# A routed expert layer: shared gate halves moved into the routing, dense parts made early, paired additions, weights of one expert first

## What was changed

The gate half of shared unit 4 is issued inside `counts`, between the matmuls of the prefix sums and the wait for `before_ok`; the gate half of unit 5 is issued after `cumulate`, ahead of `slot_experts`; the up halves stay where the whole units were. The high and low parts of dense blocks 0 and 1 get a buffer of their own (`first_r`, its room taken from two routing tiles that now lie in `early`) and are made ahead of the loop, and both dense gate and up products are issued together after it. The additions of the first 3 planes are made on two token blocks at a time, and are spread over the dense blocks by the table `SUMS_AT`. SyncE loads the weights of the first expert alone, waits for the first two row blocks, and then loads the next three experts; ScalarE issues the first two row loads ahead of the splitting of the weights.

```diff
-        choice = sb("choice", [P, C, E])
+        choice, replaced = (early[:, n * C * E:(n + 1) * C * E].rearrange("p (c e) -> p c e", c=C) for n in range(2))
+        first_r = sb("first_r", [P, 2, 2, KB, P], fp32r)
...
+        SUMS_AT = [0, 0, 1, 3, 4, 6, 7, 9, PLANES_BESIDE * C // 2]
...
+        def all_parts(c):
+
+            if c < 2:
+                return first_r[:, c, 0, :, :], first_r[:, c, 1, :, :]
+            return r_hi[:, c % 2, :, :], r_lo[:, c % 2, :, :]
...
             experts = [used_expert(r) for r in range(3)]
-            for r in range(3):
-                load_gu(sp, experts[r], r)
+            load_gu(sp, experts[0], 0)
+            load_down(sp, experts[0], 0)
+            experts.append(used_expert(3))
             announce(gu_in, 0, 1, gu_there)
-            experts.append(used_expert(3))
-            load_down(sp, experts[0], 0)
+            for f in range(2):
+                sp.wait_ge(row_in[f], 16)
+            load_gu(sp, experts[1], 1)
+            load_down(sp, experts[1], 1)
+            announce(d_in, 0, 1, down_there)
+            load_gu(sp, experts[2], 2)
             announce(gu_in, 1, 1, gu_there)
+            load_down(sp, experts[2], 2)
             load_gu(sp, experts[3], 3)
-            load_down(sp, experts[1], 1)
+            announce(d_in, 1, 1, down_there)
             announce(gu_in, 2, 1, gu_there)
...
             for f in range(2):
+                load_rows(slice(f * P, (f + 1) * P), first_waiteds[f], f)
+            for f in range(2):
                 nth = number(act, first_nths[f])
                 act.wait_ge(gu_there, (nth & (E - 1)) + 1)
                 weights_high(act, nth, f)
-            for f in range(2):
-                load_rows(slice(f * P, (f + 1) * P), first_waiteds[f], f)
...
             for f in range(2, AHEAD):
                 load_rows(slice(f * P, (f + 1) * P), first_waiteds[f], f)
+            act.wait_ge(sh_out, C)
+            for c in range(2):
+                all_high(act, c)
...
             weights_low(v, number(v, first_nths[2]), 0, 3)
+            for c in range(2):
+                all_low(v, c)
...
             v.wait_ge(rT_ok, quads * R + 2)
-            for c in range(2):
-                all_low(v, c)
...
-                for k in range(PLANES_BESIDE):
-                    if c == 0:
+                if c == 0:
+                    for k in range(PLANES_BESIDE):
                         v.wait_ge(back_in[k], 16)
-                    v.wait_ge(all_sum, c * (PLANES_BESIDE + 1) + k + 1)
-                    v.tensor_tensor(fin[:, c, :], fin[:, c, :], back[k][:, c, :], ALU.add).then_inc(all_sum, 1)
-            v.wait_ge(all_sum, C * (PLANES_BESIDE + 1))
+                beside = [(pair, k) for pair in range(C // 2) for k in range(PLANES_BESIDE)]
+                for pair, k in beside[SUMS_AT[c]:SUMS_AT[c + 1]]:
+                    cs = slice(2 * pair, 2 * pair + 2)
+                    v.wait_ge(all_sum, 2 * pair + 2)
+                    if pair + k > 0:
+                        v.wait_ge(beside_sum, pair * PLANES_BESIDE + k)
+                    v.tensor_tensor(fin[:, cs, :], fin[:, cs, :], back[k][:, cs, :], ALU.add).then_inc(beside_sum, 1)
+            v.wait_ge(beside_sum, C // 2 * PLANES_BESIDE)
...
-            def shared_gate_up(u):
+            def shared_gate_up(u, parts=(0, 1)):
...
-                for which in range(2):
+                for which in parts:
...
                 ins.then_inc(pre_ps, 1)
+                shared_gate_up(UNITS - 2, (0,))
                 pe.wait_ge(cnt_ok, 1)
                 pe.wait_ge(before_ok, 1)
...
             counts()
-            shared_gate_up(UNITS - 2)
+            shared_gate_up(UNITS - 2, (1,))
             cumulate()
+            shared_gate_up(UNITS - 1, (0,))
             slot_experts()
             needs()
-            shared_gate_up(UNITS - 1)
+            shared_gate_up(UNITS - 1, (1,))
...
-            all_gate_up(0)
+            for c in range(2):
+                all_gate_up(c)
...
-                if c + 1 < C:
+                if 2 <= c + 1 < C:
                     all_gate_up(c + 1)
```

More of the change, by code:

```diff
@@ L167, in xattn_moe_kernel @@
         top8 = sb("top8", [P, C, 8])
-        replaced = sb("replaced", [P, C, E])
         mask_bf = sb("mask_bf", [P, C, E], bf16)
@@ L265, in xattn_moe_kernel @@
         pe_sum, y_sum, done = sem("pe_sum"), sem("y_sum"), sem("done")
-        far_ok, zeros_ok = sem("far_ok"), sem("zeros_ok")
+        far_ok, beside_sum = sem("far_ok"), sem("beside_sum")
         all_hi, all_lo, all_gu, all_silu, all_inter, all_turned, all_iT, all_out, all_sum = (
@@ L378, in all_high @@
                 act.wait_ge(all_gu, c - 1)
-            act.activation(r_hi[:, c % 2, :, :], tokens(c), ACT.Copy).then_inc(all_hi, 1)
+            act.activation(all_parts(c)[0], tokens(c), ACT.Copy).then_inc(all_hi, 1)
         def all_low(v, c):
@@ L384, in all_low @@
                 v.wait_ge(all_gu, c - 1)
-            v.tensor_tensor(r_lo[:, c % 2, :, :], tokens(c), r_hi[:, c % 2, :, :].bitcast(fp32), ALU.subtract).then_inc(all_lo, 1)
+            high, low = all_parts(c)
+            v.tensor_tensor(low, tokens(c), high.bitcast(fp32), ALU.subtract).then_inc(all_lo, 1)
         def all_gated(act, c):
@@ L446, in _ @@
             experts = [used_expert(r) for r in range(3)]
-            for r in range(3):
-                load_gu(sp, experts[r], r)
+            load_gu(sp, experts[0], 0)
+            load_down(sp, experts[0], 0)
+            experts.append(used_expert(3))
             announce(gu_in, 0, 1, gu_there)
-            experts.append(used_expert(3))
-            load_down(sp, experts[0], 0)
+            for f in range(2):
[4 more added lines that the diff above has]
+            load_gu(sp, experts[2], 2)
             announce(gu_in, 1, 1, gu_there)
+            load_down(sp, experts[2], 2)
             load_gu(sp, experts[3], 3)
-            load_down(sp, experts[1], 1)
+            announce(d_in, 1, 1, down_there)
             announce(gu_in, 2, 1, gu_there)
[L456 to L459, removed]
             load_down(sp, experts[3], 3)
             announce(d_in, 2, 1, down_there)
+            announce(gu_in, 3, 1, gu_there)
             e, first = used_expert(R), first_slot(1)
@@ L707, in _ @@
             act.wait_ge(inter_ok, quads * R + 1)
-            for c in range(2):
-                all_high(act, c)
             all_gated(act, 0)
@@ L1138, in shared_gate_up @@
                                         xfT[:, k, h * TH:(h + 1) * TH], start=(k == 0), stop=(k == KB - 1))
-                ins.then_inc(sh_gu, 1)
+                if 1 in parts:
+                    ins.then_inc(sh_gu, 1)
             def shared_down(c):
@@ L1297, in all_gate_up @@
                 b = c % 2
-                parts = [(gu, r, k) for k in range(KB) for gu, r in ((gu_hi, r_hi), (gu_lo, r_hi), (gu_hi, r_lo))]
+                high, low = all_parts(c)
+                parts = [(gu, r, k) for k in range(KB) for gu, r in ((gu_hi, high), (gu_lo, high), (gu_hi, low))]
                 for n, (gu, r, k) in enumerate(parts):
-                    ins = pe.matmul(GB[b][:, 0:GU], r[:, b, k, :], gu[:, 0, k * GU:(k + 1) * GU],
+                    ins = pe.matmul(GB[b][:, 0:GU], r[:, k, :], gu[:, 0, k * GU:(k + 1) * GU],
                                     start=(n == 0), stop=(n == len(parts) - 1))
                 ins.then_inc(all_gu, 1)
-            all_gate_up(0)
+            for c in range(2):
+                all_gate_up(c)
             nth = number(pe, nths[0])
@@ L1320, in _ @@
                 if c >= 2:
-                    pe.wait_ge(all_sum, (c - 2) * (PLANES_BESIDE + 1) + 1)
+                    pe.wait_ge(all_sum, c - 1)
                 for n in range(2):
```

## The program it belongs to

```python
scores = sigmoid(xf @ gate_w.T)                 # 1024 x 64
choice = scores + e_bias                        # 4 of 8 groups kept, then the best 8
w = 2.5 * scores[top8] / scores[top8].sum()
for e in range(64):                             # inner width 176
    y += w[:, e] * ((silu(xf @ Wg[e].T) * (xf @ Wu[e].T)) @ Wd[e].T)
y += (silu(xf @ Sg.T) * (xf @ Su.T)) @ Sd.T     # shared expert, inner width 352
return x + y
```

## The kernel as it stood

| | |
|---|---|
| median of 3 runs | 341.3 us (341.21 to 341.8) |
| the profiled execution's own time, its span | 343.7 us, 341.7 us |
| busy: TensorE, VectorE, ScalarE, GpSimd | 80%, 77%, 50%, 48% |
| mean granted TensorE clock | 0.929 |
| shares of the chain that ended last: TensorE, DMA, VectorE | 49%, 20%, 15% |

### One profiled run, no edit

One profiled execution on the slowest core, in us unless ns is written; L12 is line 12 of the kernel. 1 busy time (PEld: TensorE's weight loads), 2 busy tenths in 40 slices (PEclk: granted clock), 3 DMA queues, 4 the chain that ended last, 5 costly groups with the idle time before them and its releaser, 6 DMA issues.

```text
span 341.7 us, 7723 instructions
## 1 busy us (share of the span) xinstructions
PE 273.9 (80%) x1457; PEld 217.9 (64%) x1458; DVE 263.4 (77%) x733; ACT 170.7 (50%) x413; POOL 165.2 (48%) x179
## 2 busy tenths in 40 slices
PE   0113299977957999998899999999999999838990
PEld 0002165443546888887788797888988888737740
DVE  3999949984334788887688787898888888826996
ACT  1482664310021676675576666766767666612400
POOL 8001600317756777577436777777777344310000
PEclk9999659966898999999899999999999999958997
DMA  7999999923695777689779897986886675879903
GB/s 252 364 422 424 421 423 420 417 115 123 198 307 164 198 235 218 197 231 316 212 225 291 267 292 211 284 243 178 274 260 196 218 214 151 241 260 409 358 1 123
DMA packets 36933, 88.45 MB, mean 259 GB/s; under 512 B 6071, under 2 KB 24339, under 8 KB 33580
## 3 DMA queue, kind: packets, MB, share of 16 engines
q1 hardware_dynamic: 18524, 57.06, 46.3%
q10 hardware_dynamic: 11664, 13.98, 16.4%
q0 software_dynamic: 6720, 17.17, 13.5%
HBM read 45.47 MB, written 46.57 MB: 269 GB/s over the span
## 4 chain that ended last, share of the span: by engine, by line
PE 49%; DMA 20%; DVE 15%; issue 6%; SPq 5%; ACT 3%; ACTq 2%; DVEq 0%; POOLq 0%
PE bank L1243 14%; PE bank L1284 12%; PE bank L1137 8%; DMA d_ring<-w_down 5%; DMA early_c<-w_gu 5%; DMA rows<-xs 4%; PE bank L1270 4%; PE bank L1237 3%; DMA xc<-ys 3%; DMA xc<-ctx_kn 2%; SPq L437 2%; PE bank L1122 2%; SPq L440 2%; DVE x L1069 1%; DVE x L1074 1%
## 5 line engine op out<-in xcount | busy, mean ns | idle before, releaser
L583 POOL DMA_INDIRECT ys<-early,home x76 | 78.9, 1039 | 48.5 <-DVE early L1046 30.2
L567 POOL DMA_INDIRECT xs<-xw,sidx x64 | 66.7, 1043 | 36.9 <-issue 25.4
L1284 PE MATMUL bank<-d_ring,early_c 88*128 x304 | 80.5, 387 | 0.6 <-issue 0.4
L357 DVE TENSOR_TENSOR gu_lo<-early_c,gu_hi 128x704 fp32r<-128x704 f32 x79 | 70.0, 885 | 0.1
L353 ACT ACTIVATE gu_hi<-early_c 128x704 fp32r x79 | 61.7, 782 | 3.0 <-issue 3.0
L1284 PEld LDWEIGHTS bank<-d_ring,early_c 88*128 88x128 f32 x304 | 52.5, 191 | 9.4 <-issue 3.5
L1243 PE MATMUL bank<-gu_hi,r_hi 128*128 128x352 f32 x154 | 56.7, 368 | 0.0
L1243 PE MATMUL bank<-gu_hi,r_lo 128*128 128x352 f32 x154 | 50.0, 325 | 0.0
L1243 PE MATMUL bank<-gu_lo,r_hi 128*128 128x352 f32 x154 | 49.9, 324 | 0.0
L691 ACT ACTIVATE early_c<-bank 88x256 f32<-88x256 f32 x76 | 28.9, 381 | 31.3 <-PE bank L1270 31.1
L1046 DVE TENSOR_SCALAR early<-bank,rows 128x256 f32<-128x256 f32 x76 | 36.7, 482 | 6.3 <-PE bank L1284 2.4
(11 more groups left out here) (246 smaller groups left out, 341.6 us busy)
## 6 DMA issues: line engine op xcount, KB each, us to landing
xs<-rows SPq DMA_DIRECT2D x17, 1348.0 KB, 29.3
rows<-xs ACTq DMA_DIRECT2D x81, 168.5 KB
early_c<-w_gu SPq DMA_DIRECT2D x37, 352.0 KB, 4.1
d_ring<-w_down SPq DMA_DIRECT2D x36, 176.0 KB
late<-ys SPq DMA_DIRECT2D x2, 1024.0 KB, 6.2
xc<-ys SPq DMA_DIRECT2D x2, 1024.0 KB, 9.7
early<-ys SPq DMA_DIRECT2D x2, 1024.0 KB, 13.7
ys<-early,home POOLq DMA_INDIRECT x76
```

The costliest lines, as they stand in the source:

```text
L357: v.tensor_tensor(gu_lo[:, b:b + 1, :], gu_ring[:, bass.ds(nth % R, 1), :], gu_hi[:, b:b + 1, :].bitcast(fp32), ALU.subtract).then_inc(glo ...
L567: pool.indirect_dma_start(out=xs, out_offset=bass.IndirectOffsetOnAxis(ap=sidx[:, c, at:at + 1], axis=0), in_=xw[:, c, :], in_offset=None, ...
L583: pool.indirect_dma_start(out=ys, out_offset=bass.IndirectOffsetOnAxis(ap=home[:, place:place + 1], axis=0), in_=y[:, place, :], in_offset ...
L1284: ins = pe.matmul(OB[b][:, 0:H], iT[:, b, s, :], d_ring[:, place, s, :], start=(s == 0), stop=(s == 1))
```

## Timing with the edit

Change in run time: +0.83%.

The changed kernel takes 344.0 us (median of 11 runs, 341.9 to 348.3) against 341.4 us before (338.0 to 343.5). The ratio is 1.0083 with a 95% interval of 1.0054 to 1.0112: about 2.8 us slower.

What follows compares the result with a forecast made beforehand. The prediction took a serial handover between engines to bound the kernel where the change acts. It summed 341.3 - 5.5 (start) - 1.3 (tail) = 334.5 us, range 330.5 to 338.5.

Steps and rivals of the forecast that it cites:

- 5.5 from the start: Routing and loop start: first routed product some 8 us earlier, less 2.5 us for the loop, 5.5 us net gain.
- 1.3 from the tail: Tail after the third plane: 22 additions of 0.44 us become 12 of 0.70 us, 1.3 us less.
- the parts made in advance fall inside that wait and give nothing: Tail: VectorE waits until 312.2 for the third plane, so dense parts made in advance gain nothing.
- 4 us for a shared unit that ends earlier: Routing: the second gate half fits its wait, so the last shared unit ends about 4 us earlier.
- 4 us for a lighter first row load: Loop start: first rows, loaded beside fewer weights than three experts', give about 4 us more.
- those 8 us: Loop start: the first routed matmul group could start some 8 us earlier, before the amount taken off.
- the 3.2 us: Routing: the gate half of a shared unit was taken to last about 3.2 us on TensorE.
- the 1.3 us forecast: Routing: the first gate half overfills its 1.85 us wait, so offsets and the 64 scatters come about 1.3 us later.
- The 2.5 us that were taken off for the loop: Loop: later row blocks wait for scatters and an earlier loop runs closer behind them; 2.5 us of the gain lost.
- The named way to the other side: Loop: late scatters pace row loads, delayed weights stall some 2 us beyond the gain, 343 us; chance of slower 0.05.

Runs made afterwards that it cites:

- the two profiles of before: Profiles of the unedited kernel before: the first from an execution of 343.7 us, the second from a later run without an edit, measured 341.5 us, span 339.5.
- the new start alone: Against the kernel before: shared gate halves in routing waits, first expert's weights alone, first two row loads ahead of the weight split; old tail kept; 340.2 us, ratio 0.9958.

## Afterwards

### Why the prediction was wrong

The prediction was 334.5 us, a gain of 6.8 us: 5.5 from the start and 1.3 from the tail. Measured were 344.0 us, a loss of about 2.8 us (ratio 1.0083).

**The main cause.** The dense parts made in advance cost the time, together with a wait that they were not freed from. They let TensorE begin the dense products 2.0 us behind the last routed result instead of 4.7 us (298.0 against 296.0; before, 303.2 against 298.5), and by 307.2 it had done all that the program allowed: in the first dense block VectorE waits for three planes from memory, and the third landed only at 309.3. TensorE stood still for 3.1 us, its clock fell from 2.4 to 1.2 GHz (granted clock 0.50 from 310 to 314), and dense blocks 2 and 3 took 4.3 and 3.0 us instead of 2.4 each. From the landing of the third plane to the first whole-plane addition 19.8 us passed instead of 16.8, though the same dense products were left to do. Three runs show it. With the tail of the change alone (parts in advance and additions by pairs, the old start) the kernel took 344.2 us (ratio to before 1.0075); with the whole change but without the parts in advance 341.5 us (0.9994); with the parts kept and the wait moved to the first use of each plane 337.4 us (0.9881), at a granted clock of 1.00 through the whole stretch.

The Trainium skill, "TensorE: Matmul & The Clock Gate", Part 1, says that the array's clock is gated by its recent activity, half rate being the default, and lists two states, half and full rate. The traces agree: 0.50 behind the wait, 1.00 where TensorE stayed busy.

**The step that failed** was "the parts made in advance fall inside that wait and give nothing". They do fall inside it, but that is not nothing: work that ran up to the end of the wait had brought TensorE's clock up by then, and moved forward it left a hole. The additions of dense blocks 1 and 3 lie 7.3 us apart in the changed kernel, 4.8 us in the kernel before, and 4.6 us in the changed kernel without the parts in advance, at full clock. The clock was in the profile of before (0.50 from 304 to 308, 1.00 from 312) and was left out of the sum. With three idle products put into the hole the two additions lie 6.1 us apart; the kernel took 341.6 us in place of 344.0, which the intervals do not quite separate.

**The additions by pairs**, put at 1.3 us less, cost about 0.9 us instead. The forecast counted VectorE's work, 22 additions of 0.44 us against 12 of 0.70, as if VectorE set the pace. But a dense block passes from VectorE through TensorE, ScalarE and TensorE back to VectorE, with VectorE waiting in between (in the changed kernel for ScalarE 0.70 us, for TensorE 0.18 us). At full clock the four rounds from dense block 3 to 7 take 8.9 to 9.2 us in all eight profiles, with pairs and without. Behind the last block three additions of 0.70 us then stand where three of 0.44 stood: from its addition to the first whole-plane addition pass 2.8 us with pairs in five profiles, and 1.9 us without in three. The times fit, without proving it: the new start takes 341.5 us with pairs (0.9994) and 340.2 us without (0.9958), and the intervals overlap.

**The start**, put at 5.5 us net, was at best right in its sign, and far too large: alone it made the kernel about 1.4 us faster (340.2 us, ratio 0.9958, interval 0.9919 to 0.9997), and on top of the new tail it gave nothing that was measured (1.0083 with it, 1.0075 without). The forecast added 4 us for a shared unit that ends earlier and 4 us for a lighter first row load. The first routed product did come 7.0 us earlier than in the first profile of before, close to those 8 us, but partly by luck. The unit ended 8.1 us earlier, because a gate half takes 1.96 us and not 3.2: the 3.2 us were read from a stretch at low clock. In the three profiles with the old start the granted clock from 66 to 92 us was 0.74 to 0.80, in the five with the new start, which fills the waits there, 0.98 to 1.00. So the half delayed no scatter, against the 1.3 us forecast: they began at 77.23, against 76.64 and 77.26 in the two profiles of before. Then the rows had to wait until the first rank was scattered, at 91.1, 3.3 us earlier than before. The load itself was 4.1 us shorter, as told.

The 2.5 us that were taken off for the loop were too few. The next row load met the weights that had been put off (4.69 us instead of 2.64) and the product behind it ran at half clock, so that the first routed block was finished only 3.4 to 3.8 us earlier; at the last block 0.7 to 2.4 us were left. The Trainium skill, "Trainium Kernel Development and Optimization", Key Constraints, says that transfers from the SyncE, ScalarE and GpSimd queues run on the same 16 DMA engines and interleave; the lengthened row load agrees. How much of this lead belongs to the new start is open: in the profile of the old start with the new tail the clock stayed at 1.00 from 92 to 106 us (0.88 and 0.76 in the two profiles of before), the first routed block was finished as early as in the changed kernel (107.70 against 107.88) and the last one 2.2 us earlier. Where the rest goes inside the loop was not settled either. ScalarE's waits for weights in it grew from 4.4 and 3.1 us in the two profiles of before to 7.3 us, but with the old start and the new tail they were 8.4 us too, so the earlier start is not shown to cause them.

The named way to the other side, scatters and late weights that stall the loop to 343 us, is not what happened: the new start alone did not lose time (340.2 us). The two halves measured alone, 1.4 us less and 2.6 us more, add up to a loss of 1.2 us where the whole change lost 2.8 us; the difference of 1.6 us is within their intervals.

### What to carry to other kernels

Before moving work out of a wait because it "costs nothing there", look at what the engine does for the rest of that wait: if it only reaches the same wait sooner, it stands idle longer, and here TensorE came back at half clock. Work in advance paid when the wait moved with it (337.4 us): wait for each transfer at its first use, not for all of them ahead of the first block. Fewer and longer instructions on one engine save nothing where a round through several engines sets the pace, and they lengthen the end if the last of them stand alone there. A duration read from a stretch of low granted clock does not hold when the change fills the gaps that lowered the clock.

### What the runs showed of the hardware

Filling TensorE's waits in the routing made its products there faster: the last two shared units took 6.48 and 5.71 us before, at a granted clock of 0.74 from 66 to 92 us, and their four halves take 1.96, 1.98, 1.88 and 1.96 us after, at 0.98. All three profiles with the unfilled waits show 0.74 to 0.80 there, all five with the filled ones 0.98 to 1.00. The granted clock also differs between executions of one kernel: from 36 to 50 us it was 0.55 in one profile of the kernel before and 1.00 in the other. And the clock can fall after work has resumed: in the changed kernel with three idle products put into its hole, behind a pause of 1.92 us that followed them, six dense products still ran at full clock (0.96 us for the six), and the next six took 1.74 us. VectorE and GpSimd were not independent either: one VectorE instruction of the routing on 128x8 values took 0.17 us in the four profiles where it began ahead of GpSimd's product of 128x512 values. In the four where it began during that product it took 1.03 to 1.27 us and ended 0.02 to 0.03 us behind it; why is open. This is the 0.6 us by which the offsets came later in the changed kernel and in the second profile of before.
